# The experts' layer norm taken per token: centred tokens from matmuls with tiles of x as weights

## What was changed

In the expert blocks the centring is done with each 128x128 tile of x as the weights and the centring matrix as the moving operand, so the centred tokens come out as tokens by channels. ScalarE squares them, VectorE sums the squares per token (128x4), and Ln and Exp run on 128x4. The logits are matmuls of x's tiles with centred routing weights (one matmul centres them, VectorE copies them), multiplied by the token's factor on VectorE. The copy of the tokens that is scattered is bank a times the factor, on VectorE; in the second kind of block the factor is multiplied into the gates first. The averaging matmul and the four transposes are gone, and the rank matmuls move from bank a to bank b. Separately, the `keep_clock` matmuls take start and stop from whether the named bank has an open accumulation; callers mark an open bank with `OPEN`.

```diff
-    def keep_clock(self, bank, some, zeros):
-
-        self.matmul(bank, some, zeros, start=False, stop=False, skip_group_check=True)
+    def keep_clock(self, bank, some, zeros, is_open):
+
+        self.matmul(bank, some, zeros, start=not is_open, stop=not is_open, skip_group_check=True)
...
         for p in going:
             for bank, *read in p.free_banks if p.engine == "pe" else ():
+                is_open = bool(read) and read[0] is OPEN
+                read = read[is_open:]
                 if all(k in self.value and self.value[k][2] <= e.free for k in read):
                     while e.free + e.keep_time() < until and e.needed():
                         for k in read:
                             e.wait_ge(*self.value[k][:2])
-                        e.keep_clock(bank, *self.keep)
+                        e.keep_clock(bank, *self.keep, is_open)
...
         self.row_size = self.w["rows"].shape[-1] // E
-        self.xn = self.take(COLS)
-        self.norm = layer_norm(self, "x", self.ready, self.x, self.xn)
+        self.squares = self.take(COLS)
         mark = self.used
         self.by_slot = self.take(self.BLOCKS, P)
         after = self.used
         self.used = mark
         self.by_token = self.take(2, TILES, P)
         self.used = after - COLS
-        self.h = [self.xn, self.take(COLS)]
+        self.h = [self.squares, self.take(COLS)]
+        self.route_centred = self.h[1][:, 0:self.w["w_route"].shape[-1]]
         self.used = mark
...
-    def pe_route(self, e, n, turn_read):
-        E, w = self.E, self.w
+    def pe_route(self, e, n, a_free):
+
+        E, w, center = self.E, self.w, self.c["center"]
         e.wait_ge(*(yield self.loaded()))
-        yield from self.norm.pe(e)
-        e.wait_ge(*(yield self["normed", "x"]))
+        e.wait_ge(*(yield self.ready))
+        e.matmul(self.b[:, 16 * TILES:16 * TILES + n], center, w["w_route"]).then_inc(*self.post("route", "weights"))
         for t in range(TILES):
-            last = e.matmul(self.a[:, t * 16:t * 16 + n], self.xn[:, t * P:(t + 1) * P], w["w_route"])
+            last = e.matmul(self.a[:, t * P:(t + 1) * P], self.x[:, t * P:(t + 1) * P], center)
+        last.then_inc(*self.post("centred", "x"))
+        e.wait_ge(*(yield self["token", "weights"]))
+        for t in range(TILES):
+            last = e.matmul(self.b[:, t * 16:t * 16 + n], self.x[:, t * P:(t + 1) * P], self.route_centred)
         last.then_inc(*self.post("route"))
-        for t in range(TILES):
-            last = e.transpose(self.b[:, t * P:(t + 1) * P], self.xn[:, t * P:(t + 1) * P], self.c["ident"])
-        last.then_inc(*self.post("turn", "x"))
-        e.wait_ge(*(yield self["router", "kept"], None, (self.b, turn_read)))
+        e.wait_ge(*(yield self["router", "kept"], None, (self.b, self["logits"]), (self.a, a_free)))
         all_tokens = over(self.m["causal"][:, P - 1:P], [P, P])
-        e.matmul(self.a[:, 0:TILES * E], self.m["causal"], self.kept, start=True, stop=False)
+        e.matmul(self.b[:, 0:TILES * E], self.m["causal"], self.kept, start=True, stop=False)
         for t in range(TILES - 1):
             later = over(self.kept[:, t:t + 1, :], [P, TILES - 1 - t, E])
-            e.matmul(self.a[:, (t + 1) * E:TILES * E], all_tokens, later, start=False, stop=(t == TILES - 2))
+            e.matmul(self.b[:, (t + 1) * E:TILES * E], all_tokens, later, start=False, stop=(t == TILES - 2))
         for t in range(TILES):
-            last = e.matmul(self.a[:, TILES * E:(TILES + 1) * E], all_tokens, self.kept[:, t, :], start=(t == 0), stop=(t == TILES - 1))
+            last = e.matmul(self.b[:, TILES * E:(TILES + 1) * E], all_tokens, self.kept[:, t, :], start=(t == 0), stop=(t == TILES - 1))
         last.then_inc(*self.post("route", "ranks"))
 
-    def pe_blocks(self, e, b_free):
...
+    def act_norm(self, e):
+        e.wait_ge(*(yield self["centred", "x"]))
+        e.activation(self.squares, self.a, ACT.Square).then_inc(*self.post("squares", "x"))
+        e.wait_ge(*(yield self["router", "variance"], ACT.Ln))
+        e.activation(self.rstd, self.row, ACT.Ln, scale=1.0 / P, bias=self.c["eps"][:, 0:1]).then_inc(*self.post("norm", "logvar"))
+        e.wait_ge(*(yield self["norm", "logvar"], ACT.Exp))
+        e.activation(self.rstd, self.rstd, ACT.Exp, scale=-0.5).then_inc(*self.post("rstd", "x"))
+
+    def dve_norm(self, e, n, logits, key):
+
+        e.wait_ge(*(yield self["route", "weights"]))
+        e.tensor_copy(self.route_centred, self.b[:, 16 * TILES:16 * TILES + n]).then_inc(*self.post("token", "weights"))
+        e.wait_ge(*(yield self["squares", "x"]))
+        e.tensor_reduce(self.row, v2(self.squares, P), AX, ALU.add).then_inc(*self.post("router", "variance"))
+        e.wait_ge(*(yield self["rstd", "x"]))
+        e.wait_ge(*(yield self["route"]))
+        e.tensor_tensor(logits, v2(self.b[:, 0:16 * TILES], 16)[:, :, 0:n], over(self.rstd.unsqueeze(2), [P, TILES, n]), ALU.mult).then_inc(*self.post(*key))
+
...
-        yield from self.norm.act(e)
-        e.wait_ge(*(yield self["turn", "x"]))
-        e.activation(self.by_token[:, 0], v2(self.b, P), ACT.Copy).then_inc(*self.post("token", "x"))
+        yield from self.act_norm(e)
...
-        yield from self.norm.dve(e)
+        e.wait_ge(*(yield self.ready))
         e.memset(self.lang, 0.0).then_inc(*self.post("router", "lang_zero"))
-        e.wait_ge(*(yield self["route"]))
-        e.tensor_tensor(self.logits, over(w["b_route"].unsqueeze(1), [P, TILES, L + E]),
-                        v2(self.a[:, 0:16 * TILES], 16)[:, :, 0:L + E], ALU.add).then_inc(*self.post("logits"))
+        yield from self.dve_norm(e, L + E, self.logits, ("router", "raw_logits"))
+        e.wait_ge(*(yield self["router", "raw_logits"]))
+        e.tensor_tensor(self.logits, self.logits, over(w["b_route"].unsqueeze(1), [P, TILES, L + E]), ALU.add).then_inc(*self.post("logits"))
         e.wait_ge(*(yield self["router", "lang_zero"]))
         yield from row_exp_dve(self, e, "lang", self["logits"], self.logits[:, :, 0:L], self.lang[:, :, 0:L], self.row, L)
+        e.tensor_tensor(self.by_token[:, 0], v2(self.a, P), over(self.rstd.unsqueeze(2), [P, TILES, P]), ALU.mult).then_inc(*self.post("token", "x"))
         yield from row_scale(self, e, "lang", self["row", "exp", "lang"], self.lang[:, :, 0:L], self.row, L)
...
-        yield from self.norm.act(e)
-        e.wait_ge(*(yield self["route"]))
-        e.activation(self.scores, v2(self.a[:, 0:TILES * 16], 16)[:, :, 0:self.E], ACT.Copy).then_inc(*self.post("logits"))
+        yield from self.act_norm(e)
         yield from row_exp_act(self, e, "route", self.scores)
...
-        yield from self.norm.dve(e)
+        yield from self.dve_norm(e, E, self.scores, ("logits",))
         yield from row_exp_dve(self, e, "route", self["logits"], self.scores, self.scores, self.row, E)
...
-        e.wait_ge(*(yield self["turn", "x"]))
         e.wait_ge(*(yield self["router", "pair_gate"]))
+        e.tensor_tensor(self.pair_gate, self.pair_gate, over(self.rstd.unsqueeze(1), [P, 2, TILES]), ALU.mult).then_inc(*self.post("router", "pair_factor"))
+        e.wait_ge(*(yield self["router", "pair_factor"]))
         for i in range(2):
-            last = e.tensor_tensor(self.by_token[:, i], v2(self.b, P), over(self.pair_gate[:, i, :].unsqueeze(2), [P, TILES, P]), ALU.mult)
+            last = e.tensor_tensor(self.by_token[:, i], v2(self.a, P), over(self.pair_gate[:, i, :].unsqueeze(2), [P, TILES, P]), ALU.mult)
         last.then_inc(*self.post("router", "tokens"))
```

More of the change, by code:

```diff
@@ L252 @@
 PATIENCE = 500
+OPEN = "open"
 SCRATCH = 6384
@@ L729, in pe @@
                 if n < N:
-                    free = ((self.a, self["acc", bt, 0]),) if n > 1 else ()
+                    free = ((self.a, OPEN, self["acc", bt, 0]),) if n > 1 else ()
                     e.wait_ge(*(yield self["softplus", "delta_raw", bt] if n == 0 else self["cmul", bt, n - 1], None, *free))
@@ L926, in pe @@
                 rows = slice(32 * g, 32 * g + 32)
-                open_b = self.b, self["masked", t - 1, 3] if t else self["token", "v_tok"]
+                open_b = self.b, OPEN, self["masked", t - 1, 3] if t else self["token", "v_tok"]
                 e.wait_ge(*(yield self["one_head", t, g], None, open_b))
@@ L1084, in lay_out @@
         self.kept = v2(self.kept, E)
-        self.top, self.row = self.take(TILES, 8), self.take(TILES)
+        self.top, self.row, self.rstd = self.take(TILES, 8), self.take(TILES), self.take(TILES)
         self.over_block, self.more, self.blocks = self.take(E, 3), self.take(E), self.take(E)
@@ L1120, in pe_route, with pe_blocks @@
         last.then_inc(*self.post("route", "ranks"))
-    def pe_blocks(self, e, b_free):
+    def pe_blocks(self, e, a_free):
         for g in range(4):
             bank, blocks = (self.a, self.b)[g % 2], range(4 * g, min(4 * g + 4, self.BLOCKS))
```

(25 more changed lines are left out.)

## The computation

```python
def _layernorm(x, axis=-1, eps=1e-05):
    m = jnp.mean(x, axis=axis, keepdims=True)
    v = jnp.var(x, axis=axis, keepdims=True)
    return (x - m) / jnp.sqrt(v + eps)
...
def _L0_ffn_ref(x, router_w, router_b, lang_w, lang_b, w1, b1, w2, b2):
    lang_probs = jax.nn.softmax(x @ lang_w.T + lang_b, axis=-1)
    ...
    router_logits = x @ router_w.T + router_b + 0.1 * expert_weights
    top_p, top_i = jax.lax.top_k(jax.nn.softmax(router_logits, axis=-1), 2)
    top_p = top_p / top_p.sum(axis=-1, keepdims=True)
    h = jax.nn.gelu(jnp.einsum('bsd,edh->bseh', x, w1) + b1, approximate=False)
    expert_out = jnp.einsum('bseh,ehd->bsed', h, w2) + b2
    sel = jnp.take_along_axis(expert_out, top_i[..., None], axis=2)
    return (top_p[..., None] * sel).sum(axis=2)
...
def _L2_ffn_ref(x, gate_w, w1, w2, w3):
    scores = jax.nn.softmax(x2d @ gate_w.T, axis=1)
    top_scores, sel = jax.lax.top_k(scores, 2)
    ...
    routed_in = x2d[token_idx] * top_scores[:, None]
    # each routed token goes through its expert: (silu(xe @ w1[e]) * (xe @ w3[e])) @ w2[e]
    # and is added to its token's row
```

## Baseline

| | before |
|---|---|
| time, median of 3 (lowest to highest) | 3885.95 us (3876.86 to 3894.31) |
| the profiled execution's own time | 3875.2 us |
| its span | 3873.9 us |
| TensorE matmul busy | 3203.3 us (83%) |
| VectorE busy | 2566.8 us (66%) |
| ScalarE busy | 2223.9 us (57%) |
| GpSimd busy | 1493.3 us (39%) |
| granted TensorE clock, mean | 0.926 of full |

### Its profile

How to read it: one execution, slowest core, us unless ns; L and a number is a source line. 1 busy time by engine, 2 the same in 40 slices (tenths; PEclk the granted TensorE clock), 3 DMA queues, 4 the chain that set the end, 5 groups by cost and what they waited for, 6 DMA issues and landing times.

```text
span 3873.9 us, 54239 instructions
## 1 busy us (share of the span) xinstructions
PE 3203.3 (83%) x19198; PEld 1877.9 (48%) x19392; DVE 2566.8 (66%) x6180; ACT 2223.9 (57%) x4842; POOL 1493.3 (39%) x1308
## 2 busy tenths in 40 slices
PE   3676888899899998989898787878888787889876
PEld 1244546765554555445554333645466465544432
DVE  3887984566678767677878998768543545466532
ACT  2445543643766666667676655757385475667542
POOL 2554565344445633133664566543212311122100
PEclk9988999999999999999999999989799898999765
DMA  5122113221200011110100002333324332232210
GB/s 203 44 85 75 60 56 97 87 64 52 76 19 1 1 30 40 45 48 8 47 1 21 31 28 65 96 108 113 78 83 125 100 98 87 72 84 52 47 26 6
DMA packets 193607, 238.39 MB, mean 62 GB/s; under 512 B 36984, under 2 KB 154168, under 8 KB 191288
## 3 DMA queue, kind: packets, MB, share of 16 engines
q1 hardware_dynamic: 169016, 157.43, 14.3%
q0 software_dynamic: 24320, 77.47, 6.5%
HBM read 183.61 MB, written 53.74 MB: 61 GB/s over the span
## 4 chain that ended last, share of the span: by engine, by line
PE 48%; DVE 22%; ACT 11%; issue 8%; POOL 5%; another core or an unknown queue 3%; DMA 2%; SPq 1%; DVEq 0%; ACTq 0%; POOLq 0%
PE psum L309 44%; DVE scratch L360 8%; ACT scratch L349 7%; DVE scratch L372 4%; PE psum L325 4%; DVE scratch L380 3%; ACT L345 2%; POOL scratch L360 2%; DVE scratch L364 2%; POOL slots_in L427 2%; ACT L349 2%; DVE scratch L368 1%; SPq L440 1%; DVE scratch L376 1%
## 5 line engine op out<-in xcount | busy, mean ns | idle before, releaser
L349 ACT ACTIVATE scratch<-psum 128x512 f32<-128x512 f32 (+8 forms) x1812 | 841.0, 494 | 888.9 <-PE psum L309 669.5
L309 PE MATMUL psum<-scratch 128*128 128x128 f32 (+15 forms) x8016 | 952.1, 324 | 152.1 <-ACT scratch L349 32.0
L360 POOL TENSOR_TENSOR scratch<-scratch 128x512 f32<-128x512 f32 (+3 forms) x536 | 684.9, 1290 | 829.3 <-DVE scratch L388 316.5
L349 ACT ACTIVATE scratch<-scratch 128x255 f32<-128x255 f32 (+8 forms) x1368 | 619.3, 479 | 491.2 <-DVE scratch L372 242.3
L309 PEld LDWEIGHTS psum<-scratch 128*32 128x32 f32 (+8 forms) x8016 | 594.7, 147 | 537.0 <-issue 224.6
L309 PE MATMUL psum<-scratch,w_constants 128*128 128x512 f32 (+2 forms) x848 | 430.0, 598 | 28.8 <-ACT scratch L349 21.8
L372 DVE TENSOR_TENSOR_SCAN scratch<-scratch 128x512 f32<-128x512 f32 x256 | 416.3, 1627 | 39.0 <-POOL scratch L360 39.0
L360 DVE TENSOR_TENSOR scratch<-scratch,psum 128x512 f32<-128x512 f32 (+2 forms) x532 | 309.9, 587 | 144.3 <-PE psum L309 100.6
L325 PE MATMUL psum<-w_constants,scratch 128*128 128x128 f32 (+2 forms) x1880 | 322.5, 292 | 80.5 <-ACT scratch L349 20.8
L380 DVE TENSOR_REDUCE scratch<-psum 128x2 f32<-128x512 f32 (+2 forms) x336 | 226.4, 677 | 232.2 <-PE psum L309 197.6
L309 PE MATMUL psum<-scratch,w_early 128*128 128x256 f32 (+10 forms) x912 | 296.7, 462 | 73.7 <-DVE scratch L360 43.8
(11 more groups left out here) (106 smaller groups left out, 4284.5 us busy)
## 6 DMA issues: line engine op xcount, KB each, us to landing
scratch<-b_out SPq DMA_DIRECT2D x80, 384.0 KB
slots_out<-scratch SPq DMA_DIRECT2D x112, 128.0 KB
q_stack<-scratch SPq DMA_DIRECT2D x72, 192.0 KB, 2.6
scratch<-q_out SPq DMA_DIRECT2D x96, 96.0 KB
scratch<-slots_in SPq DMA_DIRECT2D x16, 512.0 KB
q_out<-scratch SPq DMA_DIRECT2D x40, 192.0 KB, 3.1
scratch<-slots_in SPq DMA_DIRECT2D x16, 448.0 KB
scratch<-q_stack SPq DMA_DIRECT2D x24, 288.0 KB
```

What stands on the lines that cost most here:

```text
L309: return self.engine.matmul(out, lhsT, rhs, start=start, stop=stop, **kw)
L349: return self.engine.activation(out, src, function, **kw)
L360: return self.engine.tensor_tensor(out, a, b, op)
```

## A guess before measuring

No single engine was taken to bound the kernel; expert-block norms were latency-bound. Path saving up to 12 us and engine relief about 7 us led to 11 us taken: 3886 to 3875 us, 8 times in 10 between 3843 and 3904.

## On the chip

Slower: a run takes 1.3% more time than it did.

The changed kernel takes 3933.0 us (median of 8 runs, 3926.14 to 3939.84); the kernel before takes 3880.27 us (median of 8, 3875.77 to 3894.31) on the same chips. The ratio is 1.0132, with a 95% interval of 1.0117 to 1.0147: some 51 us slower. Every ratio in this document is to the kernel before as it ran beside the run in question. The prediction was 3875 us, with 3843 to 3904 us as its range.

The account below looks back on a forecast made before the run.

Parts of the forecast that it names:

- no single engine bounds the kernel: Whole kernel: TensorE busy 83% of the span, but the chain that ended last lies on it for only 48%.
- The prices on ScalarE and VectorE: Expert-block norms: 128x512 reduction 0.68 us, 128x4 Ln and Exp some 0.2 us each; ScalarE 19 us less, VectorE 9 more.
- TensorE's relief: Expert-block norms: without averaging matmul and four transposes, TensorE has some 0.9 us less per norm, 14 us over 16 norms.
- The path of a norm: Expert-block norm, a latency-bound string of short operations hopping between engines: shorter by about 3 us per norm.
- a gain of 11 us: Whole kernel: the gain taken, with estimates of 12 us by path and about 7 us by engine relief.
- the path's 12 us for a stream: Four expert-block norms per stream, about 3 us each: 12 us if all lay on the path.
- the engines' relief at the chain's shares: Over 16 norms: TensorE's 14 us at 48%, ScalarE's 19 at 11%, VectorE's 9 against at 22%: about 7 us.
- the error given to the rewritten order: Whole kernel: the rewritten static order adds an error of either sign, larger than the 11 us gain.
- The rival that the prediction named: Expert-block norms: two VectorE visits before the logits, and a costlier new order; ends at 3908 us; slower by over 0.5%: 0.17.

## Looking back

### Why the prediction was wrong

The main cause of the 1.3% is the fixed order of the instructions that the scheduler wrote anew when the kernel was built, not the work of the new norm. With the new norm kept and every engine's order held as it was before, the kernel took 3876.07 us, 1.0025 of the kernel before; with the old norm in the order of the changed kernel it took 3954.3 us, 1.0226. The changed kernel itself is at 1.0132. (The old norm in the changed kernel's order leaves a wrong output, by a relative 0.12. A kernel with the order of the kernel before and an output as wrong took 1.0001, so the fault in the values isn't what costs.)

Step by step:

- That no single engine bounds the kernel was right. ScalarE had 78 us less to do and the time rose; 67 us of that are 52 table loads fewer (357 before, 305 after, at 1283 ns each), which came with the order and not with the norm.
- The prices on ScalarE and VectorE were right. The reduction over 128x512 took 0.68 us, Ln and Exp on 128x4 took 0.30 and 0.20 us. With the order held, VectorE had 9.3 us more work (9 forecast) and ScalarE 18.2 us less (19 forecast). TensorE's relief was forecast at 0.9 us per norm, 14 us in all, of which 0.45 and 0.4 us, for the averaging matmul and the transposes, were estimates that no row states. Without the zero matmuls TensorE's busy time fell by 9 us (2957.9 to 2948.9 us, the order held), and two traces of one and the same order differ by 3.5 us there. The matmuls overlap, so such a busy time is a rough measure: in the kernel before, 8,016 of them with a mean of 324 ns are 2,597 us, and the page has 952 us for them. The Trainium skill, "Perfetto Trace Analysis", section "Identifying the Most-Contended Engine", says that matmul busy time is not a good measure of how close a kernel is to the roofline, because matmuls are pipelined; those two numbers agree.
- The path of a norm did get shorter where the order was made for it: from the end of the block before to the two experts found, by 2.2 us in the first kind of block and 2.6 us in the second (old and new norm in the same new order), against about 3 us forecast. In the order made for the old norm it was 0.6 and 0.3 us. There, in the one norm followed in the trace, the ready product waited some 5 to 6 us behind another stream's scan in VectorE's list, and the scan waited for GpSimd. Each kernel in its own order, the way to the logits got shorter by 3.7 and 5.3 us, but the way to the two experts found went from 22.1 to 22.7 us in the first kind of block and from 17.3 to 14.8 us in the second.
- The step from there to a gain of 11 us failed. Taking the path's 12 us for a stream, or the engines' relief at the chain's shares, supposes that the rest of the order stays as it was. With the order held, the sum was not 11 us less but 0.25% more, 8 to 10 us.
- The step that missed most, and that put the measured time outside the range, is the error given to the rewritten order. The prediction called it larger than the gain and of either sign, and then gave it some 30 us to each side of 3875 us; with the new norm, the scheduler's own order cost 1.1% (1.0132 against 1.0025), about 42 us. Moving one constant of the scheduler, the time by which it holds back a ScalarE step that needs another table, from 500 to 450 or to 600 ns, with no computation changed, took the kernel before from 1 to 0.983 and to 1.0112, that is from 3882 us to 3818 and to 3932 us. (At 600 ns the output is wrong, by a relative 0.041, so the slow end rests on a kernel that is not sound.) A range that honours this spread is nearly twice as wide, and the measured 3933 us lies at its edge.
- The rival that the prediction named, two visits to VectorE behind other streams' work and a worse order, named the side. Its first half is at most a small part of the cost: with both visits and the old order the loss was 0.25%. Its second half is what happened, and the whole came to 51 us instead of 22.

What stays open is why the orders of the new norm were all slow: four values of the constant gave 1.0129 to 1.0138, where the same four gave 0.983 to 1.0112 with the old norm. Three of the four share their first part, with two streams only about 20 us apart where they had been 155 us apart, so they are nearly one draw; the fourth, with those streams 108 us apart, was just as slow.

### What to carry to other kernels

When a scheduler writes the instruction order from modelled durations, an edit has two effects: what the work is worth, and what the new order is worth. Here the second was the larger by far, so before such an edit is judged, measure the kernel before under a few settings of the scheduler that change no computation, to learn the spread, and measure the edit with the old order replayed as well as with its own. A saving of a few microseconds on a path can be worth nothing where the engine that comes next works off a fixed list whose head waits for somebody else.

### What was not expected

One constant of the scheduler, moved by 50 ns, made the kernel before 1.7% faster (3818.3 us, interval of the ratio 0.9813 to 0.9846), more than the change was ever meant to give. The scheduler's own clock was of little help in finding such an order: it ends at 3622 us for the changed kernel with the constant at 400 and at 3700 us with it at 500, and the chip took 3916.58 and 3933.0 us; it ends at 3649 and 3645 us for the old norm at 600 and 500, and the chip took 3932.44 us and 3882.0 us. And the flags with which a zero matmul is issued, writing or accumulating, made no difference to the time: with only these changed the ratio was 1.0001. They did to the values: a bank named as free while a finished result still waited in it had done no harm with the old norm and the constant at 400 or 450 ns, and with the writing flags the output came out wrong, by a relative 0.12. The full change drops that name.
